# Splitting the expert weights and the query/key lengths into pieces, and reordering the head, in an eight-core audio tower

## The chip, the cores and the metric

The kernel runs on all 8 cores of one Trainium2 chip; each core works on 4 of the 32 batch elements and no data passes between cores. The metric is the device time in microseconds (us) of the slowest core. The engines of a core are called PE (matmuls; its weight loads are PEld), DVE (vector), ACT (scalar functions), POOL and SP (which issues most of the DMAs).

## The reference

For each batch element, a token filter, a cosine attention with a learned relative bias, and a mixture of eight experts follow each other:

```python
# tok: keep the 187 best of 375 tokens, in order of score, each times a sigmoid of its score
scores = einsum('bnf,fo->bn', inputs, score_proj)
_, top_idx = top_k(scores, N // 2)
h = take(inputs, top_idx) * sigmoid(take(scores, top_idx))
# attn (8 heads of 8), on layernorm(h)
qn = q / max(norm(q), 1e-12);  kn = k / max(norm(k), 1e-12)
attn = softmax(qn @ kn.T * exp(min(logit_scale, log 100)) + bias)
h = h + (attn @ v) @ proj_w.T + proj_b
# ffn (8 experts, 2 chosen), on layernorm(h), normed a second time with gamma and beta
logits = xn @ Wr + br;  w = softmax of the two largest, scattered to 8 columns
y = sum over e of w[e] * (gelu(xn @ W1[e] + b1[e]) @ W2[e] + b2[e])
return h + y
```

## The kernel before

Everything is written out by hand: each engine has its own list of instructions, and semaphores tie the lists together. An engine takes its own list strictly in order, so an instruction that waits holds all that stand behind it. A batch element is cut in two tiles of 94 tokens. The four elements are called 0 to 3.

**The head** (up to about 33 us) scores and ranks the tokens. `rank_column(b, c)` and `place_column(b, c)` on DVE make the one-hot matrices, `gather(b)` on PE picks the tokens with them, `gathered_tokens(b)` on ACT copies them to `hsel`. `moments`, `ln_step`, `ln_roots` and `normalise` are the layernorm, for elements 0 and 1 (group 0), then 2 and 3 (group 1). `queries_keys_values(b)` makes Q, K and V. `squares(b)` on ACT squares Q and K; `len_step(g, 0)` on DVE sums the squares over each head (the reduction into `len_v`), `len_step(g, 1)` scales them, `len_roots(g)` on ACT takes the logarithm and the exponential, `len_step(g, 2..4)` on DVE is one Newton step in three instructions, and `scale_heads(b)` on DVE makes `qn`. Each of these lengths steps handles the two elements of a group in one instruction. `high_parts`, `repeated_parts` (ACT) and `low_parts` (DVE for element 0, POOL for the others) split `qn` in two fp16 parts in `stack`, which `transpose_heads(b)` on PE turns; `queries_turned` (ACT) and `keys_turned` and `transposed_keys` (ACT and DVE) copy the result to `qT1` and `kT`. In the head PE has few matmuls of its own, and `keep_awake(n)` puts n matmuls of no use between them.

**Each element's attention** has eight steps. `row_max(b, n)` on PE makes logits of two heads and `split_max(b, n)` on DVE takes their row maxima into `stack`. `queries_less_max(b, g)` transposes the queries with the maxima of group g (it needs four maxima, or all eight), and ACT copies them to `qT2`; `logits(b, u)` on PE then makes the final logits and `exps(b, u)` on ACT takes the exponential. `weigh` multiplies by V. `attention_out`, `outputs_back`, `divide`, `normed_outputs`, `normed_out`, `project` and `add_attention` finish the element while the next one is under way.

**The expert weights** arrive by DMA, issued in the head by SP. The kernel keeps `w1` and the router's `wr` as pairs of fp16 parts: `high_weights()` on ACT makes the high parts of both and of the bias rows `b2hi`, `low_weights()` on DVE the low parts, `bias_rows()` on DVE the rows of `b2rows`. ACT runs `high_weights()` between `exps(2, 4)` and `normed_out(1)`, DVE runs the other two between `split_max(3, 1)` and `split_max(3, 2)`, and they wait on the same semaphore `experts_ready`, which ACT raises only with its last of three instructions. The maxima of element 3 are taken while element 2's logits are made.

**The experts** follow from about 80 us: `route`, `first`, `gelu`, `second` and the weighted sum.

Of the kernel before, what the change touches and what calls it, by code (L numbers as in the profile page):

```python
# [17 lines left out]
E, HID = 8, 128  # L18
# [4 lines left out]
TP, TC = 125, 3  # L23
# [18 lines left out]
NEWTON = 3  # L42
# [46 lines left out]
def audio_tower(nc, x, small, weights, row_params, experts, w1_twice, w2_rows, b2_twice, rel_log, out):  # L89
# [7 lines left out]
    with ctx:  # L97
# [6 lines left out]
        def sem(name):  # L104
# [137 lines left out]
            c_small c_weights c_rows m2b_scaled t1_act kT_zero low0_done sooner_done spare""".split()  # L242
# [11 lines left out]
         sooner_done, spare) = [S[n] for n in names]  # L254
# [125 lines left out]
        def _(act):  # L380
# [55 lines left out]
            def len_roots(g):  # L436

                b0, count = GROUPS[g]
# [145 lines left out]
            squares(0)  # L584
            squares(1)
            queries_keys_values(0)
            queries_keys_values(1)
            len_roots(0)
# [25 lines left out]
            len_roots(1)  # L614
# [32 lines left out]
            high_weights()  # L647
# [38 lines left out]
        def _(dve):  # L686
# [144 lines left out]
            def scale_heads(b):  # L831
                dve.wait_ge(len_steps, (2 + NEWTON) * (group_of(b) + 1))
# [823 lines left out]
```

## Time and profile before

| | |
|---|---|
| time before, median of 3 runs | 110.07 us (109.85 to 113.12) |
| the profiled execution's own time | 109.89 us |
| its span on the slowest core (core 6) | 108.2 us |
| spans of the eight cores | 106.2 to 108.2 us |
| mean granted TensorE clock of the cores | 0.959 to 0.975 |
| PE busy, DVE busy, ACT busy on core 6 | 94.0 us, 77.5 us, 58.9 us |

The time is that of the whole execution; the span runs from the first to the last instruction of a core, so 1.7 us lie around the span. PE's busy time includes the matmuls of no use in the head. The granted clock is a share of full speed: 1.00 is 2.4 GHz and 0.50 is 1.2 GHz.

### The profile page before, as it was taken

What the parts mean: (1) busy time and instruction counts of PE and PEld (TensorE: products, weight loads), DVE (VectorE), ACT (ScalarE), POOL (GpSimd) and SP (SyncE); (2) the same over time, 40 slices, a digit from 0 to 9 for tenths busy, and PEclk for the clock granted to TensorE, in tenths of its full rate; (3) what the DMA queues carried; (4) which work ended last, traced back from release to release, by engine and by line L of the source; (5) the groups of instructions that cost most, each with busy time, mean ns of one, the idle gap of its engine ahead of it and who ended that gap; (6) DMA issues with size and microseconds to landing.
All of it is one profiled execution on the core that took longest, in us unless ns stands there. A gap on an engine that the chain in (4) does not pass through costs nothing.

```text
span 108.2 us, 2549 instructions; the slowest of 8 cores (106.2 to 108.2 us)
## 1 busy us (share of the span) xinstructions
PE 94.0 (87%) x913; PEld 70.5 (65%) x913; DVE 77.5 (72%) x265; ACT 58.9 (54%) x157; POOL 20.9 (19%) x57
## 2 busy tenths in 40 slices
PE   1999998997989999968999943999798999999960
PEld 1765896996778766545855822645575688798750
DVE  5769969998898537654472567547776789999382
ACT  3982712543826766575876571125569765647130
POOL 7560300010040000030400000000000006678810
PEclk9999999999999999999999996569999999999996
DMA  2610340694000000000000000000000000000000
GB/s 45 108 51 2 88 85 0 169 279 174 0 3 0 0 6 0 0 3 0 0 6 0 0 0 0 6 0 0 0 0 6 0 3 0 9 15 16 17 13 14
DMA packets 4514, 3.02 MB, mean 28 GB/s; under 512 B 1251, under 2 KB 4243, under 8 KB 4501
## 3 DMA queue, kind: packets, MB, share of 16 engines
q1 hardware_dynamic: 4351, 2.81, 10.4%
q10 hardware_dynamic: 150, 0.04, 0.5%
q8 instruction: 7, 0.11, 0.5%
q14 instruction: 6, 0.05, 0.2%
HBM read 2.65 MB, written 0.21 MB: 26 GB/s over the span
## 4 chain that ended last, share of the span: by engine, by line
PE 60%; DVE 23%; ACT 7%; issue 5%; POOL 2%; ACTq 0%; POOLq 0%; DVEq 0%
PE s L1301 8%; PE s L1404 7%; PE s L1393 6%; PE s L1275 5%; PE s L1305 4%; PE s L1277 4%; DVE stack L864 4%; PE MB L1321 3%; PE s L1370 2%; PE s L1421 2%; PE s L1236 2%; PE s L1196 2%; DVE yw L981 2%; DVE n_z L911 2%; PE s L1285 1%
## 5 line engine op out<-in xcount | busy, mean ns | idle before, releaser
L864 DVE TENSOR_REDUCE stack<-s 94x2 f16<-94x374 f32 x32 | 17.0, 546 | 13.0 <-PE s L1277 12.8
L512 ACT ACTIVATE P<-s 94x376 f32<-94x376 f32 (+1 forms) x32 | 15.2, 478 | 15.9 <-PE s L1305 12.6
L1301 PE MATMUL s<-bias_k,flip 96*94 96x376 f16 (+1 forms) x64 | 16.7, 344 | 0.0
L372 POOL TENSOR_TENSOR yw<-yw 94x256 f32<-94x256 f32 (+2 forms) x18 | 9.1, 505 | 38.9 <-DVE yw L981 37.9
L1404 PE MATMUL s<-ident 128*128 128x128 f16 (+1 forms) x178 | 14.2, 236 | 2.3 <-POOL ident L318 2.3
L1404 PEld LDWEIGHTS s<-ident 128*128 128x128 f16 (+1 forms) x178 | 12.5, 109 | 3.5 <-POOL ident L318 2.3
L559 ACT ACTIVATE hT<-s,experts_p 128x188 f32<-128x188 f32 x32 | 11.2, 421 | 3.5 <-PE s L1370 3.4
L1275 PE MATMUL s<-bias_q,flip 96*94 96x374 f16 x32 | 11.3, 352 | 1.3 <-ACT qT L492 0.6
L1277 PE MATMUL s<-kT,qT 128*94 128x374 f16 x32 | 10.9, 341 | 0.0
L1305 PE MATMUL s<-qT,kT 128*94 128x188 f16 (+1 forms) x64 | 10.9, 252 | 0.0
L1305 PEld LDWEIGHTS s<-qT,kT 128*94 128x94 f16 (+1 forms) x64 | 8.3, 129 | 2.9
L1393 PE MATMUL s<-w,hT 128*94 128x64 f32 x96 | 10.0, 249 | 0.0
L1393 PEld LDWEIGHTS s<-w,hT 128*94 128x94 f32 x96 | 8.8, 162 | 1.4 <-issue 1.1
L1301 PEld LDWEIGHTS s<-bias_k,flip 96*94 96x94 f16 (+1 forms) x64 | 7.1, 132 | 2.5 <-issue 0.6
L1321 PE MATMUL MB<-P,V 93*32 93x188 f32 (+1 forms) x128 | 8.3, 345 | 0.0
L1370 PE MATMUL s<-xsT,w1s 128*128 128x188 f16 x64 | 7.8, 245 | 0.3 <-ACT hT L559 0.3
L351 POOL TENSOR_TENSOR stack<-qn,stack 94x128 f16<-94x128 f32 x6 | 2.4, 424 | 27.4 <-ACT stack L479 27.4
L1275 PEld LDWEIGHTS s<-bias_q,flip 96*94 96x94 f16 x32 | 4.1, 127 | 4.3 <-issue 1.6
L1370 PEld LDWEIGHTS s<-xsT,w1s 128*128 128x128 f16 x64 | 5.1, 101 | 1.4 <-ACT hT L559 0.7
L743 DVE SCALAR_TENSOR_TENSOR flags<-s,sc,before 125x375 f16<-125x375 f32 x9 | 5.2, 605 | 0.4 <-PE s L1196 0.3
L505 ACT ACTIVATE qT<-s 128x188 f16<-128x188 f16 x8 | 2.6, 322 | 5.1 <-PE s L1285 5.0
L1285 PE MATMUL s<-ident,stack 94*128 94x94 f16 x16 | 2.1, 222 | 3.3 <-DVE stack L864 3.2
(189 smaller groups left out, 173.0 us busy)
## 6 DMA issues: line engine op xcount, KB each, us to landing
bias_k<-bias_scratch SPq DMA_DIRECT2D x2, 423.0 KB, 6.7
w1raw<-w_twice_dram SPq DMA_DIRECT2D x1, 512.0 KB
bias_q<-bias_scratch SPq DMA_DIRECT2D x1, 421.5 KB, 4.8
X<-in_x_dram SPq DMA_DIRECT2D x4, 90.0 KB, 3.6
w<-w_rows_dram SPq DMA_DIRECT2D x1, 256.0 KB, 6.2
out_dram<-yo SPq DMA_DIRECT2D x4, 23.5 KB
out_dram<-yo SPq DMA_DIRECT2D x4, 23.2 KB
w_all<-weights_dram SPq DMA_DIRECT2D x1, 65.0 KB
```

The costliest lines, as they stand in the source:

```text
L372: nc.gpsimd.tensor_tensor(yw[:, m, 0:half, :], yw[:, m, 0:half, :], yw[:, m, half:2 * half, :], ALU.add).then_inc(y_sum, 1)
L512: nc.scalar.activation(P[0:rows, pair, 2 * k:2 * k + 2, :].rearrange("p j l -> p (j l)"), s2[0:rows, 512 * k:512 * k + 2 * LQ], ACT.Exp, s ...
L559: nc.scalar.activation(hT[:, e, 2 * b:2 * b + 2, :].rearrange("p t l -> p (t l)"), layer1[n % 4][:, 0:LQ], ACT.Gelu, bias=b1c[:, e:e + 1], ...
L864: nc.vector.tensor_reduce(stack[:, b, half, 0, 2 * j:2 * j + 2, 24:25], s1[0:HALF, 512 * (n % 2):512 * (n % 2) + 2 * NSEL].rearrange("p (h ...
L1275: mm(o.rearrange("p (h m) -> p h m", h=2), flip16[:, :], bias_q[:, 2 * j:2 * j + 2, shear:shear + NSEL], start=True, stop=False)
L1277: mm(o.rearrange("p (h m) -> p h m", h=2), qT1[:, b, g, half * HALF:(half + 1) * HALF], kT[:, b, g, hh:hh + 2, 0:NSEL], start=False, stop= ...
L1301: mm(s2[0:rows, at:at + 2 * LQ].rearrange("p (h l) -> p h l", h=2), flip16[:, 0:rows], bias_k[:, part, h0:h0 + 2, shear:shear + LQ], start ...
L1305: last = mm(s2[0:rows, at + j * LQ:at + (j + 1) * LQ], kT[:, b, g, 2 * k + j, tile * HALF:tile * HALF + rows], qT2[:, g, :], start=False, ...
L1321: last = mm(MB[QW * hh:QW * hh + QW, g * LQ:(g + 1) * LQ], V[0:rows, b, tile, 4 * g + hh, :], P[0:rows, u, hh, :], start=tile == 0, stop=t ...
L1370: last = mm(layer1[n % 4][:, 0:LQ], w1s[:, e, part, :], xsT[:, 2 * b:2 * b + 2, :].rearrange("p t l -> p (t l)"), start=part == 0, stop=pa ...
L1393: last = mm(o[:, (e - at) * C:(e - at + 1) * C], hT[:, e, m, :], w2[:, e, :], start=False, stop=True, skip_group_check=True)
L1404: mm(bank[:, 0:128], operand[:, :], operand[:, :], start=True, stop=True)
```

## The change

The lengths of elements 0 and 1 are no longer computed together: a table `LENGTHS` has element 0 alone, element 1 alone, then elements 2 and 3, and `len_step` and `len_roots` index it. `scale_heads` waits for its own entry. The expert weights are split elsewhere and in pieces: `high_weights()` (w1 and wr only) stands on ACT just ahead of the first `queries_less_max(0, 0)`, `high_biases()` (b2hi) between `exps(1, 3)` and `exps(1, 4)`; `low_weights(half)` does four experts at a time, on DVE before and after `split_max(1, 2)`; `bias_rows()` stands before `split_max(3, 0)`. Three semaphores take the place of one. The head is reordered on PE, ACT and DVE: `gather(3)` moves from before `transpose_heads(0)` to before `row_max(0, 2)`, fewer matmuls of no use stand between `gather(2)` and `transpose_heads(0)`, and the placing of element 3 on DVE comes after both `scale_heads`. Two small moves are made in element 1: `queries_turned(2)` and `keys_turned(2)` go ahead of `exps(1, 3)` and `high_parts(2)` ahead of `exps(1, 1)` on ACT. `transpose_tokens(1)` and `normed_tokens(1)` come one step later.

```diff
 GROUPS = ((0, 2), (2, 2))
+LENGTHS = ((0, 1), (1, 1), (2, 2))
@@ ACT
             def len_roots(g):
-                b0, count = GROUPS[g]
+                b0, count = LENGTHS[g]
@@ ACT
                 act.wait_ge(c_moe, 16 * 3)
                 nc.scalar.activation(w1s[:, :, 0, :], w1raw[:, :, :], ACT.Copy, scale=WSCALE)
-                nc.scalar.activation(wrs[:, 0, :], wr_raw, ACT.Copy, scale=WSCALE)
-                nc.scalar.activation(b2hi[:, :], b2raw[:, :], ACT.Copy).then_inc(experts_ready, 1)
+                nc.scalar.activation(wrs[:, 0, :], wr_raw, ACT.Copy, scale=WSCALE).then_inc(experts_ready, 1)
+
+            def high_biases():
+
+                nc.scalar.activation(b2hi[:, :], b2raw[:, :], ACT.Copy).then_inc(b2_done, 1)
@@ ACT
+            ln_roots(1)
+            high_weights()
 
             queries_less_max(0, 0)
@@ ACT
             exps(1, 0)
-            exps(1, 1)
             high_parts(2)
             repeated_parts(2)
+            exps(1, 1)
             exps(1, 2)
             attention_out(0)
+            queries_turned(2)
             queries_less_max(1, 1)
+            keys_turned(2)
             exps(1, 3)
-            queries_turned(2)
-            keys_turned(2)
+            high_biases()
             exps(1, 4)
@@ ACT
             exps(2, 4)
-            high_weights()
             normed_out(1)
@@ DVE
             def scale_heads(b):
-                dve.wait_ge(len_steps, (2 + NEWTON) * (group_of(b) + 1))
+                dve.wait_ge(len_steps, (2 + NEWTON) * (min(b, 2) + 1))
@@ DVE
+            def low_weights(half):
+
+                if half == 0:
+                    dve.wait_ge(experts_ready, 1)
+                    nc.vector.scalar_tensor_tensor(wrs[:, 1, :], wr_raw, WSCALE, wrs[:, 0, :], ALU.mult, ALU.subtract)
+                e = slice(half * E // 2, (half + 1) * E // 2)
+                nc.vector.scalar_tensor_tensor(w1s[:, e, 1, :], w1raw[:, e, :], WSCALE, w1s[:, e, 0, :], ALU.mult,
+                                               ALU.subtract).then_inc(low_done, 1)
@@ DVE
             split_max(3, 1)
-            low_weights()
-            bias_rows()
             split_max(3, 2)
@@ PE
             queries_keys_values(1)
-            keep_awake(4)
             gather(2)
-            keep_awake(46)
-            gather(3)
-            keep_awake(2)
+            keep_awake(22)
             transpose_heads(0)
             keep_awake(12)
...
             row_max(0, 0)
-            keep_awake(4)
+            keep_awake(10)
             row_max(0, 1)
-            keep_awake(6)
+            gather(3)
             row_max(0, 2)
```

On DVE, around the maxima of element 3 (the reductions `stack<-s`), the weights stand in the list like this before:

```order
L864 TENSOR_REDUCE stack<-s 94x2 x3
L872 RECIPROCAL rz<-MB 94x16
L874 TENSOR_TENSOR on<-MB,rz 94x128
L864 TENSOR_REDUCE stack<-s 94x2
L996 SCALAR_TENSOR_TENSOR w1s<-w1raw,w1s 128x8x128
L997 SCALAR_TENSOR_TENSOR wrs<-experts_p,wrs 128x8
L1003 TENSOR_SCALAR b2raw<-b2raw,ident 2x512
L1005 SCALAR_TENSOR_TENSOR b2rows<-b2hi,part_sign,b2raw 2x512
L864 TENSOR_REDUCE stack<-s 94x2 x2
```

and like this now:

```order
L871 TENSOR_REDUCE stack<-s 94x2 x2
L1012 TENSOR_SCALAR b2raw<-b2raw,ident 2x512
L1014 SCALAR_TENSOR_TENSOR b2rows<-b2hi,part_sign,b2raw 2x512
L871 TENSOR_REDUCE stack<-s 94x2
L879 RECIPROCAL rz<-MB 94x16
L881 TENSOR_TENSOR on<-MB,rz 94x128
L871 TENSOR_REDUCE stack<-s 94x2 x3
```

The weights are gone from between `split_max(3, 1)` and `split_max(3, 2)`, and only the two bias instructions stand there, one maximum earlier.

On ACT, from the copy of element 0's turned queries (`qT`) to the first copy of `queries_less_max` (the last `qT` here), the list before was:

```order
L492 ACTIVATE qT<-s 128x376
L500 ACTIVATE kT<-MA 32x2x188 x2
L432 ACTIVATE ln_y<-mv,eps 94x4
L434 ACTIVATE ln_y<-ln_y 94x4
L479 ACTIVATE stack<-qn 94x32x8
L486 ACTIVATE stack<-qn 94x2x8x8 x2
L505 ACTIVATE qT<-s 128x188
```

and it is now:

```order
L494 ACTIVATE qT<-s 128x376
L502 ACTIVATE kT<-MA 32x2x188 x2
L427 ACTIVATE hsel<-MB 94x128
L481 ACTIVATE stack<-qn 94x32x8
L488 ACTIVATE stack<-qn 94x2x8x8 x2
L434 ACTIVATE ln_y<-mv,eps 94x4
L436 ACTIVATE ln_y<-ln_y 94x4
L567 ACTIVATE w1s<-w1raw 128x8x128
L568 ACTIVATE wrs<-experts_p 128x8
L507 ACTIVATE qT<-s 128x188
```

The two weight instructions stand directly ahead of the first `queries_less_max` copy, behind the layernorm roots of the second group, which now come after element 1's parts.

On DVE in the head, from the sum of element 0's lengths to `qn` of element 1, the list was:

```order
L816 TENSOR_REDUCE len_v<-sq 94x64
L823 SCALAR_TENSOR_TENSOR len_v<-len_v,qk_inv 94x64
L743 SCALAR_TENSOR_TENSOR flags,rank<-MB,sc,before 125x375 x2
L767 SCALAR_TENSOR_TENSOR len_t<-qk_factor 94x64
L769 TENSOR_TENSOR len_t<-len_t,len_v 94x64
L771 SCALAR_TENSOR_TENSOR qk_factor<-len_t,qk_factor 94x64
L834 TENSOR_TENSOR qn<-qkv,qk_factor 94x256
L750 TENSOR_SCALAR onehot<-place,rank,gate 125x188
L844 TENSOR_TENSOR stack<-qn,stack 94x2x8x8 x2
L750 TENSOR_SCALAR onehot<-place,rank,gate 125x188 x2
L834 TENSOR_TENSOR qn<-qkv,qk_factor 94x256
```

and its beginning, up to the copy of element 0's turned keys, now is:

```order
L823 TENSOR_REDUCE len_v<-sq 94x32
L830 SCALAR_TENSOR_TENSOR len_v<-len_v,qk_inv 94x32
L750 SCALAR_TENSOR_TENSOR flags,rank<-MB,sc,before 125x375
L774 SCALAR_TENSOR_TENSOR len_t<-qk_factor 94x32
L776 TENSOR_TENSOR len_t<-len_t,len_v 94x32
L778 SCALAR_TENSOR_TENSOR qk_factor<-len_t,qk_factor 94x32
L841 TENSOR_TENSOR qn<-qkv,qk_factor 94x256
L823 TENSOR_REDUCE len_v<-sq 94x32
L830 SCALAR_TENSOR_TENSOR len_v<-len_v,qk_inv 94x32
L851 TENSOR_TENSOR stack<-qn,stack 94x2x8x8 x2
L750 SCALAR_TENSOR_TENSOR flags,rank<-MB,sc,before 125x375
L864 COPY kT<-MA 32x2x188 x2
```

Element 0's lengths are half as wide, one ranking less stands before them, and the one-hot columns of element 3 (`onehot`) have moved behind element 1's `qn`.

## Rows read from the trace of the kernel before

**Rows 1.** The page: its first line, and the granted clock in 40 slices.

```profile
span 108.2 us, 2549 instructions; the slowest of 8 cores (106.2 to 108.2 us)
PEclk9999999999999999999999996569999999999996
```

**Rows 2.** Windows of core 6: length, busy by engine, PE clock, DMA.

```profile
66.76:74.97 8.21, 8.21 (x58) 4.54 (x58) 4.17 (x20) 2.35 (x7) 0.00 (x0) 0.66 0.01 2
58.72:66.76 8.04, 4.64 (x40) 3.69 (x37) 5.04 (x11) 4.29 (x11) 0.00 (x0) 0.92 0.00 0
53.10:58.72 5.62, 5.62 (x63) 3.13 (x60) 2.70 (x6) 3.67 (x9) 0.00 (x0) 1.00 0.02 3
```

**Rows 3.** PE in order of time, 62 to 67 us: start, duration, [idle before].

```profile
62.01 0.32 PE L1277 MATMUL s<-kT,qT 128*94 128x374 f16 x1
...
63.43 0.55 PE L1344 MATMUL MB<-w_all,onT 65*94 65x64 f32 x4 [0.61 <-ACT onT L526]
66.76 0.34 PE L1285 MATMUL s<-ident,stack 94*128 94x94 f16 x2 [2.79 <-DVE stack L864]
```

**Rows 4.** DVE in order of time, 59 to 66 us.

```profile
59.83 0.55 DVE L864 TENSOR_REDUCE stack<-s 94x2 f16<-94x374 f32 x1 [1.98 <-PE s L1277]
...
63.20 1.23 DVE L996 SCALAR_TENSOR_TENSOR w1s<-w1raw,w1s 128x1024 f16<-128x1024 f32 x1 [1.58 <-ACT b2hi L567]
...
64.54 0.47 DVE L1003 TENSOR_SCALAR b2raw<-b2raw,ident 2x512 f32<-2x512 f32 x1
...
65.72 0.99 DVE L864 TENSOR_REDUCE stack<-s 94x2 f16<-94x374 f32 x2
```

**Rows 5.** ACT in order of time, 61 to 63 us.

```profile
61.51 1.04 ACT L565 ACTIVATE w1s<-w1raw 128x1024 f16<-128x1024 f32 x1
62.46 0.20 ACT L566 ACTIVATE wrs<-experts_p 128x8 f16<-128x8 f32 x1
62.56 0.61 ACT L567 ACTIVATE b2hi<-b2raw 2x512 f16<-2x512 f32 x1
```

**Rows 6.** DVE in order of time, 20 to 30 us (the head).

```profile
20.19 0.95 DVE L750 TENSOR_SCALAR onehot<-place,rank,gate 125x188 f32<-125x188 f32 x3
21.35 0.68 DVE L816 TENSOR_REDUCE len_v<-sq 94x64 f32<-94x512 f32 x1 [0.21 <-ACT sq L463]
...
24.02 0.42 DVE L834 TENSOR_TENSOR qn<-qkv,qk_factor 94x256 f32<-94x256 f32 x1
...
29.08 1.00 DVE L864 TENSOR_REDUCE stack<-s 94x2 f16<-94x374 f32 x2
```

**Rows 7.** ACT in order of time, 20 to 33 us (the head).

```profile
20.29 0.38 ACT L463 ACTIVATE sq<-s 94x256 f32<-94x256 f32 x1 [0.98 <-PE s L1236]
...
32.13 0.33 ACT L505 ACTIVATE qT<-s 128x188 f16<-128x188 f16 x1 [1.97 <-PE s L1285]
```

**Rows 8.** PE in order of time, 21 to 32 us (the head).

```profile
21.96 2.73 PE L1404 MATMUL s<-ident 128*128 128x128 f16 x46
...
26.87 0.33 PE L1255 MATMUL s<-ident,stack 94*128 94x94 f16 x4
...
31.83 0.26 PE L1285 MATMUL s<-ident,stack 94*128 94x94 f16 x2 [0.30 <-DVE stack L864]
```

**Rows 9.** Core 5's window of 26 to 28 us (columns as in 2).

```profile
26.00:28.00 2.00, 1.77 (x29) 1.39 (x25) 1.45 (x7) 1.75 (x5) 0.00 (x0) 1.00 0.21 77
```

**Rows 10.** DVE in order of time, 36 to 41 us (element 0's second half).

```profile
36.76 1.00 DVE L864 TENSOR_REDUCE stack<-s 94x2 f16<-94x374 f32 x2 [1.16 <-PE s L1277]
...
40.09 0.68 DVE L816 TENSOR_REDUCE len_v<-sq 94x64 f32<-94x512 f32 x1 [1.00 <-ACT sq L463]
```

**Rows 11.** PE and ACT in order of time, 46 to 50 us (element 1).

```profile
46.64 0.34 PE L1255 MATMUL s<-ident,stack 94*128 94x94 f16 x4 [0.43 <-POOL stack L351]
...
49.72 0.36 PE L1275 MATMUL s<-bias_q,flip 96*94 96x374 f16 x1 [0.48 <-ACT kT L500]
...
47.81 0.48 ACT L512 ACTIVATE P<-s 93x376 f32<-93x376 f32 x1 [0.22 <-PE s L1305]
```

More of the change, by code:

```diff
@@ L241, in audio_tower @@
             gelu_done y_ready y_read y_sum y_out h_copied y_last out_done half_ready half_weighed
-            c_small c_weights c_rows m2b_scaled t1_act kT_zero low0_done sooner_done spare""".split()
+            c_small c_weights c_rows m2b_scaled t1_act kT_zero low0_done sooner_done low_done
+            b2_done b2_masked spare""".split()
         S = {n: sem(n) for n in names}
@@ L253, in audio_tower @@
          half_ready, half_weighed, c_small, c_weights, c_rows, m2b_scaled, t1_act, kT_zero, low0_done,
-         sooner_done, spare) = [S[n] for n in names]
+         sooner_done, low_done, b2_done, b2_masked, spare) = [S[n] for n in names]
         gates = (gates0, gates1, gates2)
@@ L1060, in _ @@
             scale_heads(0)
-            place_column(3, 0)
+            len_step(1, 0)
+            len_step(1, 1)
             low_parts(0)
-            place_column(3, 1)
-            place_column(3, 2)
-            scale_heads(1)
-            moments(2)
+            rank_column(3, 1)
             for hh in range(2):
                 transposed_keys(0, hh)
+            for n in range(2, 2 + NEWTON):
+                len_step(1, n)
+            scale_heads(1)
+            rank_column(3, 2)
+            for c in range(TC):
+                place_column(3, c)
+            split_max(0, 0)
+            moments(2)
+            split_max(0, 1)
+            split_max(0, 2)
+            split_max(0, 3)
             moments(3)
             ln_step(1, 0)
-            split_max(0, 0)
-            split_max(0, 1)
+            split_max(0, 4)
             for n in range(1, 1 + NEWTON):
                 ln_step(1, n)
-            split_max(0, 2)
-            split_max(0, 3)
             normalise(1)
-            split_max(0, 4)
             split_max(0, 5)
@@ L1087, in _ @@
             split_max(1, 1)
+            low_weights(0)
             split_max(1, 2)
-            len_step(1, 0)
-            len_step(1, 1)
+            low_weights(1)
+            len_step(2, 0)
+            len_step(2, 1)
             split_max(1, 3)
             for n in range(2, 2 + NEWTON):
-                len_step(1, n)
+                len_step(2, n)
             split_max(1, 4)
@@ L1114, in _ @@
             split_max(2, 7)
+            bias_rows()
             split_max(3, 0)
@@ L1466, in _ @@
             row_max(0, 6)
-            transpose_tokens(1)
             logits(0, 1)
@@ L1471, in _ @@
             queries_less_max(0, 1)
+            transpose_tokens(1)
             logits(0, 3)
@@ L1568, in _ @@
             pe.wait_ge(c_moe2, 16)
-            pe.wait_ge(experts_ready, 4)
+            pe.wait_ge(experts_ready, 1)
+            pe.wait_ge(low_done, 2)
+            pe.wait_ge(b2_masked, 2)
             pe.wait_ge(t1_out, 2 * B)
```

31 lines of the change are left out of this document (12 added, 19 removed).

## The prediction, made before the result was known

> **What bounds the kernel now.** I read the page first: its strip of granted clocks is full everywhere except for four slices, 65 to 76 us [rows 1]. So there is one place where something goes wrong, and the rest of the views are read around it. The windows between successive `queries_less_max` transposes show what it costs. The half element that ends at 58.72 us takes 5.62 us, all of it PE work at full clock; the next takes 8.04 us with PE busy for 4.64 us; the one after takes 8.21 us with PE always busy, but at a mean clock of 0.66 [rows 2]. PE in order of time says why: it does nothing between `project(1)` and 66.76 us, 2.79 us long, and waits for a maximum of DVE; a shorter wait of 0.61 us for ACT's copy lies just ahead [rows 3]. DVE in turn waits 1.58 us for ACT's `b2hi`, then works on the weights until 65.72 us [rows 4], and ACT had started its weight work only at 61.51 us [rows 5]. The chain here is ACT weights, DVE weights, two maxima, PE. Elsewhere in the attention PE is nearly always busy, and in the head DVE is.
>
> **What the weights' removal from element 2 is worth.** Without them `split_max(3, 2)` follows `split_max(3, 1)` at about 61.6 us, and `split_max(3, 3)` follows its matmul, which runs at 62.01 us and takes 0.32 us [rows 3]: with about 0.55 us for a maximum [rows 4] it is done at about 62.8 us. ACT's `normed_out(1)` starts when its matmuls are done, near 62.0, and `project(1)`, now queued behind `logits(2, 6)` only, ends near 62.95. So the transpose that started at 66.76 us can start at about 63.0 us: 3.8 us. PE work of the window is then 4.3 us, which agrees with the 4.64 us busy of rows 2 less overlap with the low clock at its end. Next, PE does not go idle for 2.79 us, so the cause that I see for the low clock is gone: the rows show clock 1.00 up to the idle stretch and half clock after it. The window 66.76 to 74.97 then costs what the one of the same content cost a half element earlier, 5.62 us in place of 8.21 us: 2.6 us [rows 2]. The two windows differ in their tail of PE work by little, and DVE's extra work in it, the moments of the second norm, fits, since DVE is busy for 4.17 us there and would still have 1.4 us free. Together 6.4 us.
>
> **Where the weight work goes.** `bias_rows` takes 1.2 us (64.54 to 65.72) [rows 4] and lands ahead of `split_max(3, 0)`, before which DVE was idle for 1.98 us [rows 4]: hidden, with 0.8 us to spare; without that cover it would delay the first maximum of element 3 by 1.2 us. `b2hi` costs 0.61 us of ACT [rows 5] ahead of `exps(1, 4)`, an exponential that now comes early (below): hidden by what that gives. `low_weights` is 1.23 us for w1 [rows 4], as two halves about 0.7 us each, and the small `wr` about 0.16 us. DVE is idle for 1.16 us ahead of one pair of maxima and for 1.00 us ahead of the third group's length sum [rows 10], and the two halves stand between these: hidden. `high_weights` is the piece that is not: 1.04 us and 0.20 us, together 1.15 us in ACT's list [rows 5], directly ahead of the first `queries_less_max` copy, for which PE's first real logits wait. Its DMA is no obstacle: on core 5, the latest, transfers still run at a share of 0.21 between 26 and 28 us and nothing of weight follows [rows 9], while ACT comes to these instructions near 31 us.
>
> **The head.** Does its new order pay for that 1.15 us? I laid the lists end to end with the durations of the trace. `squares(0)` ends at 20.67 us [rows 7]. DVE's reduction of one element: 0.68 us for 512 numbers in each row; the smallest DVE instructions here take about 0.15 us, so half as many numbers take an estimated 0.42 us. Scaling, 0.18, brings it to 21.3; the two roots on ACT to 21.9, the Newton step to 22.55, `qn` of element 0 to 22.98, where it ended at 24.44 [rows 6]: 1.5 us earlier. With `gather(3)` out of the way, and 22 matmuls of no use for 46 (2.73 us) [rows 8], `transpose_heads(0)` starts at about 24.1 us in place of 26.87 [rows 8]. But DVE's list is full. After `qn(0)` stand element 1's sums, low parts, one ranking, `kT`, a Newton step, `qn(1)`, another ranking and 0.95 us of one-hot columns [rows 6] before the first maximum, which so starts at 27.5, not 29.08 [rows 6]. Moments of element 2 and three more maxima end at 30.05; the transpose `queries_less_max(0, 0)` can start on PE at about 30.2 in place of 31.83 [rows 8]. Its copy on ACT stands behind the second `ln_roots`, which now waits for the moments of element 3 (taken after the fourth maximum, to 30.7), and behind the weights: 30.7 + 0.5 + 1.15 makes 32.3 us, against 32.13 us before [rows 7]. So the head's 1.6 us are spent by the time the copy is reached. The logits behind it go a little sooner, since the filler ahead of them is already done, and `transpose_tokens(1)` moves behind them. I take 0.2 us of gain. The bounds are 1.3 us of gain (if the roots and weights hide in ACT's idle 1.97 us [rows 7]) and 1.0 us of loss (if the late `gather(3)` makes the moments of element 3 a full microsecond later).
>
> Splitting the lengths also adds instructions: five of DVE and two of ACT, and one DVE instruction for w1. The rows say that a sum over half the numbers should cost 0.42 us and not 0.34. The Trainium skill (VectorE: DVE Perf Modes, the TRN2 errata section) speaks against such a split: many small tiles pay, each for itself, a latency that one large tile pays once. By that rule the pieces cost more than their share, which my 0.42 us has in it already; taken at the full cost of the wide instruction, 0.22 for each small one, it would take 0.2 us more from the head.
>
> **Element 1.** PE waited 0.43 us for POOL's low parts at 46.64 us and 0.48 us for ACT's `kT` at 49.72 us [rows 11]. `high_parts(2)` now comes before `exps(1, 1)`, in ACT's gap, so `transpose_heads(2)` starts with no wait, and `queries_turned(2)` and `keys_turned(2)` no longer wait behind `exps(1, 3)` (at 47.81 us, 0.48 long) [rows 11]. `kT` is then complete at about 48.6, and the row at 49.72 starts at 48.65: 1.05 us. `exps(1, 3)` slips to about 48.6 and `b2hi` follows to 49.5, just as the logits for `exps(1, 4)` are ready. If these delay PE instead, the gain is 0; at best it is 1.3 us.
>
> **Sum.** 3.8 + 2.6 + 0.2 + 1.05 = 7.65 us. Against the profiled execution's 109.89 us (span 108.2) that gives 102.2 us, a span near 100.6; the median of the runs before is 110.07, so it is a run like the others. I predict 102.2 us.
>
> **Rivals.**
> - *The head pays.* The price of `high_weights` and of a late `gather(3)` shows in full: 1.0 us lost in the head in place of 0.2 gained, and half of element 1's gain goes: 103.9 us. For it: DVE is the fuller engine in the head, and the copy stands behind three things in ACT's list. Against it: each is a microsecond or less, and ACT had 1.97 us free there [rows 7].
> - *The clock falls elsewhere.* The head has fewer matmuls of no use and PE now waits more than 1 us for the first copy to `qT2`. A half-clock stretch like the one seen costs 2.6 us [rows 2]: 104.8 us. Against it: the waits of PE near 46 to 50 us left the clock at 1.00 [rows 1]. The Trainium skill (TensorE: Matmul & The Clock Gate, Part 1) states that the throttled clock is the default and activity lifts it; by that rule taking filler out of the head is a risk, and this rival is what it would do.
> - *The head gains in full:* the weights hide on ACT, 101.1 us.
> - *Slower.* The clock falls in the head for want of filler and does not come back for most of elements 0 and 1, where PE is busy nearly all of the time, so each microsecond of full-clock work costs one more. More than 7.65 us of PE work would have to run at half clock, some 15 us of elapsed time, against 5.5 seen; at 9 us of such work the time is 111.2 us. For it: only that filler is removed; against it: low clock ended by itself as soon as PE was kept busy [rows 1].
>
> **Chances.** The forecast as laid out (101.6 to 103.0) 0.58, the head pays 0.20, the clock falls once 0.10, the head gains in full 0.08, slower 0.03, and 0.01 for a gain within 2%. About 2%, or 2.2 us, is what a measurement of this kernel can tell from no change. The range from 100.7 to 104.9 us takes in the first four. Faster by over 2%: 0.95; within 2%: 0.02; slower: 0.03.
>
> **What the changed profile would show.** PEclk full in all slices but the last; no idle time of PE over 1 us between 36 and 75 us; the window between the two `queries_less_max` of element 3 near 5.6 us; `bias_rows` with DVE idle both before and after it; `transpose_heads(0)` near 24.1 us; the first `queries_less_max` copy near 32.3 us, right behind `wrs`. The prediction is wrong if ACT reaches the weights before their DMA is in, if a new wait of PE on DVE or ACT appears in element 2 once the stall is gone, or if the clock falls in another place.

## The result, and the profile after

The changed kernel takes **103.45 us** (median of 4 runs, 103.21 to 106.41) and the kernel before, on the same chip, 110.14 us (median of 4 runs, 109.85 to 113.12). The ratio is **0.9394, with a 95% interval of 0.9361 to 0.9426**: 6.1% or 6.7 us faster. The forecast was 102.2 us with a range of 100.7 to 104.9; the time lies 1.25 us above the forecast and inside the range.

In some executions of these kernels one core's span is some 3 us longer than the others', and the ratios leave such executions out; the profiled one of the changed kernel (106.41 us) is of that kind, since its core 2 starts `xn`, the layernorm's last step, 3.4 us later than core 0. So I read core 6, the core that the rows of before come from, and give core 0 where it is used.

The page of the changed kernel, its first line and the granted clock in 40 slices:

```profile
span 104.7 us, 2500 instructions; the slowest of 8 cores (100.5 to 104.7 us)
PEclk9999999999999999999999999999999999999996
```

The three low slices in the middle of [rows 1] (6, 5 and 6) are gone; the last slice, the end of the kernel, is 6 in both. The windows between successive `queries_less_max` of core 6 in the changed kernel, columns as in [rows 2]; the first one is the head, from the start of `xn` to `queries_less_max(0, 1)`:

```profile
16.77:34.93 18.16, 14.45 (x154) 11.65 (x153) 17.09 (x64) 9.93 (x30) 1.56 (x6) 1.00 0.38 93
34.93:41.47 6.54, 6.48 (x55) 4.58 (x55) 4.18 (x9) 4.30 (x12) 0.00 (x0) 1.00 0.01 3
41.47:46.30 4.83, 4.83 (x51) 3.36 (x52) 3.34 (x9) 3.09 (x11) 1.16 (x4) 1.00 0.00 0
46.30:52.09 5.79, 5.07 (x48) 3.87 (x46) 3.53 (x9) 5.34 (x15) 1.16 (x4) 1.00 0.00 1
...
57.72:61.97 4.25, 4.25 (x41) 3.63 (x37) 2.84 (x7) 2.55 (x8) 0.00 (x0) 1.00 0.00 0
61.97:67.60 5.63, 5.63 (x61) 3.23 (x60) 4.14 (x20) 2.66 (x8) 0.00 (x0) 1.00 0.01 3
```

And the four of core 6 before that answer to the first four of these:

```profile
17.43:35.66 18.23, 16.40 (x188) 13.74 (x187) 16.55 (x59) 9.10 (x27) 1.57 (x6) 1.00 0.33 93
35.66:41.55 5.89, 5.83 (x50) 4.12 (x51) 2.92 (x6) 3.83 (x11) 0.00 (x0) 1.00 0.01 3
41.55:46.98 5.43, 4.99 (x50) 3.33 (x51) 3.34 (x9) 3.70 (x13) 1.16 (x4) 1.00 0.00 0
46.98:53.10 6.12, 5.08 (x49) 3.82 (x46) 3.62 (x9) 4.35 (x13) 1.16 (x4) 1.00 0.00 1
```

Set side by side, with the last two windows of before from [rows 2], this is the account of core 6. It runs from the start of `xn`, which comes 0.66 us earlier on this core after than before: it starts at a different time on every core of one execution (16.50 to 17.65 us after, core 2 aside), and the order of the lists differs only behind it.

| window | before | after | gain |
|---|---|---|---|
| `xn` to `queries_less_max(0, 1)` | 18.23 | 18.16 | 0.07 |
| to (1, 0) | 5.89 | 6.54 | −0.65 |
| to (1, 1), then to (2, 0) | 5.43, 6.12 | 4.83, 5.79 | 0.93 |
| to (2, 1) | 5.62 | 5.63 | −0.01 |
| to (3, 0): the stall | 8.04 | 4.25 | 3.79 |
| to (3, 1): half clock before | 8.21 | 5.63 | 2.58 |
| sum | 57.54 | 50.83 | 6.71 |

**The stall** has gone entirely. PE in order of time on core 6 of the changed kernel (start, duration, [idle before]), which answers to [rows 3]:

```profile
61.48 0.33 PE L1317 MATMUL s<-qT,kT 128*93 128x188 f16 x2
61.64 0.47 PE L1356 MATMUL MB<-w_all,onT 65*94 65x64 f32 x4
61.97 0.26 PE L1297 MATMUL s<-ident,stack 94*128 94x94 f16 x2
```

`project(1)` and the transpose stand back to back, with none of the 0.61 and 2.79 us of idle time. What was put in other places is hidden there. DVE on core 6, first in element 0's second half, which answers to [rows 10], then ahead of element 3's first maximum:

```profile
36.68 1.00 DVE L871 TENSOR_REDUCE stack<-s 94x2 f16<-94x374 f32 x2 [1.81 <-PE s L1289]
...
37.67 0.68 DVE L1006 SCALAR_TENSOR_TENSOR w1s<-w1raw,w1s 128x512 f16<-128x512 f32 x1
...
38.93 0.68 DVE L1006 SCALAR_TENSOR_TENSOR w1s<-w1raw,w1s 128x512 f16<-128x512 f32 x1
40.01 0.68 DVE L823 TENSOR_REDUCE len_v<-sq 94x64 f32<-94x512 f32 x1 [0.40 <-ACT sq L465]
...
56.76 0.46 DVE L1012 TENSOR_SCALAR b2raw<-b2raw,ident 2x512 f32<-2x512 f32 x1
57.26 0.74 DVE L1014 SCALAR_TENSOR_TENSOR b2rows<-b2hi,part_sign,b2raw 2x512 f16<-2x512 f16 x1
58.82 0.55 DVE L871 TENSOR_REDUCE stack<-s 94x2 f16<-94x374 f32 x1 [0.82 <-PE s L1289]
```

Both halves of `w1s` end with DVE still waiting for ACT 0.40 us, and the bias rows with DVE waiting 0.82 us for PE: 1.36 and 1.20 us of work for which nobody waits any longer.

**The head** gave nothing. DVE, ACT and PE in order of time on core 6 of the changed kernel, which answer to [rows 6], [rows 7] and [rows 8]:

```profile
20.09 0.41 DVE L823 TENSOR_REDUCE len_v<-sq 94x32 f32<-94x256 f32 x1
...
21.95 0.42 DVE L841 TENSOR_TENSOR qn<-qkv,qk_factor 94x256 f32<-94x256 f32 x1
...
27.21 0.54 DVE L871 TENSOR_REDUCE stack<-s 94x2 f16<-94x374 f32 x1
```

```profile
30.57 0.30 ACT L434 ACTIVATE ln_y<-mv,eps 94x4 f32<-94x4 f32 x1 [1.33 <-DVE mv L767]
30.90 0.21 ACT L436 ACTIVATE ln_y<-ln_y 94x4 f32<-94x4 f32 x1
31.02 1.04 ACT L567 ACTIVATE w1s<-w1raw 128x1024 f16<-128x1024 f32 x1
31.96 0.19 ACT L568 ACTIVATE wrs<-experts_p 128x8 f16<-128x8 f32 x1
32.06 0.30 ACT L507 ACTIVATE qT<-s 128x188 f16<-128x188 f16 x1
```

```profile
23.40 0.34 PE L1267 MATMUL s<-ident,stack 94*128 94x94 f16 x4 [0.95 <-DVE stack L851]
...
30.13 0.25 PE L1297 MATMUL s<-ident,stack 94*128 94x94 f16 x2
...
32.42 0.52 PE L1313 MATMUL s<-bias_k,flip 96*94 96x376 f16 x2 [1.05 <-ACT qT L507]
...
34.93 0.26 PE L1297 MATMUL s<-ident,stack 94*128 94x94 f16 x2 [0.21 <-DVE stack L871]
35.14 0.69 PE L1236 MATMUL MB<-ident,xn 94*64 94x94 f32 x4
```

Counted from `xn`, `transpose_heads(0)` comes 2.8 us earlier than before (6.63 in place of 9.44 us), the first maximum 1.2 us (10.44 and 11.65), `queries_less_max(0, 0)` 1.0 us (13.36 and 14.40), and `queries_less_max(0, 1)` 0.07 us. The lead has drained away by then: the moments of elements 2 and 3, some 1.3 us of DVE's list (0.60 and 0.71 us on core 0), stood ahead of the first maximum and now stand among the maxima. Behind (0, 1) stand four fp32 transposes of tokens (L1236, 0.69 us) that before lay ahead of it; now they lie in a stretch where PE is busy for 6.48 of 6.54 us.

### The profile page after: what moved, and what is told of

The parts are those of the page before. It is cut to its first block, busy times and chain, and to the rows that moved or that the text cites. A ratio compares the mean times of both kernels' runs of the same rounds, so it can differ in the third digit from the quotient of the medians.

```text
span 104.7 us, 2500 instructions; the slowest of 8 cores (100.5 to 104.7 us)
## 1 busy us (share of the span) xinstructions
PE 92.8 (89%) x883; PEld 70.4 (67%) x883; DVE 78.2 (75%) x271; ACT 59.2 (57%) x159; POOL 20.9 (20%) x57
## 4 chain that ended last, share of the span: by engine, by line
PE 59%; DVE 25%; ACT 6%; issue 6%; POOL 1%; DVEq 0%; POOLq 0%; ACTq 0%
PE s L1313 8%; PE s L1416 7%; PE s L1405 6%; PE s L1287 5%; PE s L1317 4%; PE s L1289 4%; PE MB L1333 3%; PE s L1433 3%; PE s L1382 2%; PE MA L1225 2%; DVE stack L871 2%; DVE xn L814 2%; DVE flags L750 2%; DVE yw L988 2%; DVE n_z L918 2%
## 5 line engine op out<-in xcount | busy, mean ns | idle before, releaser
L1313 PE MATMUL s<-bias_k,flip 96*94 96x376 f16 (+1 forms) x64 | 15.7, 325 | 1.1 <-ACT qT L507 1.1
L1416 PE MATMUL s<-ident 128*128 128x128 f16 (+1 forms) x148 | 13.5, 257 | 2.3 <-POOL ident L320 2.3
L1416 PEld LDWEIGHTS s<-ident 128*128 128x128 f16 (+1 forms) x148 | 12.0, 122 | 3.3 <-POOL ident L320 2.3
L1287 PE MATMUL s<-bias_q,flip 96*94 96x374 f16 x32 | 10.6, 332 | 0.9 <-ACT kT L502 0.6
L1317 PE MATMUL s<-qT,kT 128*94 128x188 f16 (+1 forms) x64 | 10.4, 243 | 0.0
L1289 PE MATMUL s<-kT,qT 128*94 128x374 f16 x32 | 10.3, 323 | 0.0
L1317 PEld LDWEIGHTS s<-qT,kT 128*94 128x94 f16 (+1 forms) x64 | 7.8, 122 | 2.4
L988 DVE TENSOR_TENSOR yw<-s,wfull 94x512 f32<-94x512 f32 (+1 forms) x6 | 3.8, 638 | 1.4 <-PE s L1405 1.4
L1333 PEld LDWEIGHTS MB<-P,V 93*32 93x32 f32 (+1 forms) x128 | 2.7, 108 | 2.6 <-issue 1.0
```

Source lines behind the costliest of these rows:

```text
L1287: mm(o.rearrange("p (h m) -> p h m", h=2), flip16[:, :], bias_q[:, 2 * j:2 * j + 2, shear:shear + NSEL], start=True, stop=False)
L1289: mm(o.rearrange("p (h m) -> p h m", h=2), qT1[:, b, g, half * HALF:(half + 1) * HALF], kT[:, b, g, hh:hh + 2, 0:NSEL], start=False, stop= ...
L1313: mm(s2[0:rows, at:at + 2 * LQ].rearrange("p (h l) -> p h l", h=2), flip16[:, 0:rows], bias_k[:, part, h0:h0 + 2, shear:shear + LQ], start ...
L1317: last = mm(s2[0:rows, at + j * LQ:at + (j + 1) * LQ], kT[:, b, g, 2 * k + j, tile * HALF:tile * HALF + rows], qT2[:, g, :], start=False, ...
L1333: last = mm(MB[QW * hh:QW * hh + QW, g * LQ:(g + 1) * LQ], V[0:rows, b, tile, 4 * g + hh, :], P[0:rows, u, hh, :], start=tile == 0, stop=t ...
L1416: mm(bank[:, 0:128], operand[:, :], operand[:, :], start=True, stop=True)
```

## The experiments

Two theories stood after this comparison. **A**: the weights in element 2 caused the stall, the stall caused the half clock, their removal is all of the gain, and the new head earns nothing. **B**: the new head earns about 1.5 us and only so pays for the weights that now stand in it. All kernels ran beside the kernel before on their chip (110.1 to 110.2 us), so the ratios can be compared.

**1. The weights' new places alone.** The kernel before, with only this:

```diff
 ACT   repeated_parts(1)
+      high_weights()
 ACT   exps(1, 3)
+      high_biases()
 ACT   exps(2, 4)
-      high_weights()
 DVE   split_max(1, 1)
+      low_weights(0)
       split_max(1, 2)
+      low_weights(1)
 DVE   split_max(2, 7)
+      bias_rows()
 DVE   split_max(3, 1)
-      low_weights()
-      bias_rows()
```

> The kernel before with the weights' pieces moved to their new places and nothing else (head, lengths and element 1's order as before). Theory A (the weights' removal from element 2 is all of the gain, and the new head earns nothing): the stall of 3.8 us and the half clock of 1.6 to 2.6 us go, the weight work hides in ACT's 1.97 us of idle time before the first queries_less_max copy, so 103.9 to 104.7 us. Theory B (the new head gains about 1.5 us and only so pays for the weights in it): here the weights in the head are not paid for, and the time is 105.2 us or more.

Measured: 105.28 us, ratio 0.9561 (0.9534 to 0.9589). The stall is gone (4.25 us) and so is the half clock behind it (5.63 us), but 1.8 us of the gain is missing. It sits in element 1, where `high_biases()` now stands ahead of `queries_turned(2)`. PE on core 0 of this kernel, and two windows of it:

```profile
48.15 0.36 PE L1283 MATMUL s<-bias_q,flip 96*94 96x374 f16 x1 [1.07 <-ACT qT L493]
48.35 0.32 PE L1285 MATMUL s<-kT,qT 128*94 128x374 f16 x1
49.15 0.36 PE L1283 MATMUL s<-bias_q,flip 96*94 96x374 f16 x1 [0.48 <-ACT kT L501]
```

```profile
46.00:50.40 4.40, 2.85 (x20) 1.83 (x18) 2.33 (x6) 2.73 (x7) 0.00 (x0) 0.89 0.01 2
50.40:54.40 4.00, 4.00 (x32) 3.33 (x31) 1.29 (x3) 2.29 (x8) 1.16 (x4) 0.69 0.01 4
```

The wait for `qT` is 1.07 us, with 0.48 us more for `kT`, and the clock falls: 0.69 in the second window. The window from (1, 1) to (2, 0) takes 8.15 us on cores 0, 2, 3 and 6 and 6.63 us on the others, against 6.12 before, though the two waits are the same to 0.01 us on all eight. So a second half-clock stretch, worth 1.5 us on four cores, came up where the first was removed. The time is one that B had named (105.2 us or more), but not for B's reason: `queries_less_max(0, 1)` comes 18.23 to 18.24 us after `xn` on all cores, as before, so the weights cost the old head nothing. Neither theory had foreseen the second stretch.

**2. The same, with the biases one place on.** Kernel 1, and:

```diff
 ACT   exps(1, 3)
-      high_biases()
 ACT   queries_turned(3)
+      high_biases()
```

> weights_only with b2hi moved from behind exps(1, 3) to behind queries_turned(3), out of ACT's way to the copies for which PE waits in element 1. Theory E (b2hi in the old order of element 1 lengthens PE's waits there by 0.5 us, and this is what lets the clock fall on five of the eight cores of weights_only): the window between the second transpose of element 1 and the first of element 2 goes from 6.63 or 8.15 us back to 6.12 us on all cores, the clock stays at 1.00, and the time is 103.5 to 104.0 us. Rival (the clock falls from the sum of small waits whatever b2hi does): some cores still show over 7 us in that window, and the time is 104.8 us or more.

Measured: 103.61 us, ratio 0.9404 (0.9376 to 0.9433). The window is 6.12 us on all cores at clock 1.00, PE's wait for `qT` back at 0.56 us. The clock had fallen on four cores of kernel 1, not on the five that the expectation names. With the weights moved and nothing else, the kernel is as fast as the whole change (ratios 0.9404 and 0.9394). So moving the weights is enough for all of the 6.7 us, if `b2hi` is put where PE does not wait for it. The change itself puts `b2hi` one place earlier, and there the other edits are not worth nothing: without them, in experiment 1, the time is 1.8 us longer.

**3. The stall kept, PE kept busy in it.** The kernel before, and:

```diff
 PE    project(1)
+      keep_awake(44, bank=MA)
       queries_less_max(3, 0)
```

> The kernel before with 44 matmuls of no use (about 2.5 us at full clock) ahead of queries_less_max(3, 0), in the time in which PE waits for DVE's weights. Theory A, the idle PE is what lowers the clock: the stall stays, the half clock goes, 107.6 to 108.5 us, and the window between the two queries_less_max of element 3 takes 5.6 us. Rival, the clock falls for another reason: 110.1 us and the window stays above 7 us.

Measured: 107.54 us, ratio 0.9766 (0.9740 to 0.9792). Core 0, PE around the filler and the two windows:

```profile
63.61 0.55 PE L1344 MATMUL MB<-w_all,onT 65*94 65x64 f32 x4 [0.61 <-ACT onT L526]
63.99 2.62 PE L1404 MATMUL MA<-ident 128*128 128x128 f16 x44
66.94 0.26 PE L1285 MATMUL s<-ident,stack 94*128 94x94 f16 x2 [0.33 <-DVE stack L864]
```

```profile
58.91:66.94 8.03, 7.09 (x84) 6.11 (x80) 5.04 (x11) 4.28 (x11) 0.00 (x0) 1.00 0.01 2
66.94:72.58 5.64, 5.63 (x59) 3.24 (x59) 3.99 (x20) 2.36 (x7) 0.00 (x0) 1.00 0.00 0
```

The stall is as long as before (8.03 against 8.04 us), but the half clock is gone on all eight cores. This shows that the idle time caused the low clock, and it prices the two parts apart: 2.7 us for the clock (110.2 to 107.54), and 3.9 us more for the stall (107.54 to the 103.61 us of experiment 2).

**4. The changed kernel with the weights back in element 2.**

```diff
 ACT   ln_roots(1)
-      high_weights()
 ACT   exps(1, 3)
-      high_biases()
 ACT   exps(2, 4)
+      high_weights()
+      high_biases()
 DVE   split_max(1, 1)
-      low_weights(0)
       split_max(1, 2)
-      low_weights(1)
 DVE   split_max(2, 7)
-      bias_rows()
 DVE   split_max(3, 1)
+      low_weights(0)
+      low_weights(1)
+      bias_rows()
```

> The changed kernel with the weights (still in pieces) back in their old places in element 2. Both theories: the stall comes back with the half clock. Theory A: 108.8 to 109.6 us, since the head without the weights gains about 0.7 us and element 1's moves 0.9 us against before. Theory B: 107.6 us or less, the head gaining 1.5 us or more.

Measured: 111.56 us (111.15 to 111.65, 5 runs), against 110.2 for the kernel before; I give no ratio and read it by its windows. Core 0:

```profile
58.09:65.56 7.47, 4.64 (x40) 3.69 (x37) 5.02 (x12) 4.29 (x11) 0.00 (x0) 0.95 0.00 0
65.56:75.72 10.16, 10.16 (x59) 5.01 (x59) 5.33 (x25) 2.54 (x7) 0.00 (x0) 0.50 0.01 2
```

and PE at the end of its stall:

```profile
65.56 0.34 PE L1297 MATMUL s<-ident,stack 94*128 94x94 f16 x2 [2.22 <-DVE stack L871]
```

The stall is shorter than before, PE idle for 2.22 us in place of 2.79, but the half clock lasts longer: 10.16 us on core 0 (10.15 or 10.16 on cores 2, 3 and 4), 7.14 to 8.28 us on the others. So the price of the low clock is not one number: for the same work at full clock, 5.63 us, it was 1.5, 2.6 or 4.5 us. On core 0 another 0.5 us follows: from the window's end to the span's end it takes 33.7 us, and 33.2 us on core 6. Both theories expected less than 110 us. With the 8.21 us of core 6 before, and without that tail, the time would be about 109.1 us (an estimate: 111.56 less 1.95 and 0.5), which lies in A's range of 108.8 to 109.6 and above B's 107.6.

This kernel also settles **who sets the head**. No weights stand ahead of the first `queries_less_max` copy, and that copy comes 14.25 us after `xn` on core 0, in place of 15.32 us in the changed kernel. `queries_less_max(0, 1)` comes at 18.16 us in place of 18.19, and on core 6 at 18.16 us in both. PE on core 0 says why; where it waited 1.06 us for the copy and 0.21 us for a maximum, it now waits 0.40 us and then

```profile
35.27 0.26 PE L1297 MATMUL s<-ident,stack 94*128 94x94 f16 x2 [0.65 <-DVE stack L871]
```

both for DVE. The weights on ACT, which I had put on the path, cost nothing there.

**5. DVE made fuller in the head.** The changed kernel, and two clears of a buffer (94x512 each) that keep DVE busy for 1.03 us together, ahead of the one-hot columns of element 3:

```diff
 DVE   rank_column(3, 2)
+      for m in range(2):
+          nc.vector.memset(yw[:, m, 0:E, :].rearrange("p e d -> p (e d)"), 0.0)
       for c in range(TC):
           place_column(3, c)
```

> The changed kernel with two fills of 512 numbers in each of 94 rows added to DVE's list ahead of the one-hot columns of element 3; they change no result. If the new head is bound by DVE, the second queries_less_max of element 0 comes later by all of what they take (an estimated 0.6 to 1.2 us for both); if ACT or PE bounds it, by less than 0.3 us.

Measured, one execution: 104.61 us. On cores 0, 3 and 6 `queries_less_max(0, 1)` moved from `xn` + 18.19 to `xn` + 19.06: 0.87 of 1.03 us. On the five others it moved to 20.0 to 20.3 us. The page of the slowest core, 4, and two of its windows say why:

```profile
PEclk9999999999957999999999999999999999999995
```

```profile
27.00:30.00 3.00, 2.26 (x16) 1.97 (x17) 2.64 (x10) 0.56 (x3) 0.00 (x0) 0.77 0.03 5
30.00:33.00 3.00, 3.00 (x30) 2.55 (x28) 2.02 (x8) 0.88 (x6) 1.16 (x4) 0.66 0.01 3
```

PE's wait ahead of `gather(3)` has grown from 0.68 to 1.58 us, on all eight cores, and on five of them the clock fell within some 2 us of its end; on cores 0, 3 and 6 it stayed at 1.00 with the same wait.

**6. The same with filler in PE's two waits**, 14 more matmuls of no use ahead of `transpose_heads(0)` and 24 ahead of `gather(3)`:

```diff
 PE    gather(2)
-      keep_awake(22)
+      keep_awake(36)
...
       row_max(0, 1)
+      keep_awake(24)
       gather(3)
```

> dve_extra with 14 more matmuls of no use ahead of transpose_heads(0) and 24 ahead of gather(3), in PE's waits. Two of the three cores of dve_extra that were read had half clock for part of the head. If the wait of PE causes that, all cores show clock 1.00 in the head, and the second queries_less_max comes 19.1 us after the start of the layernorm's last step on all cores, in place of 19.1 to 20.3; the time falls by 0.2 us or nothing, since the cores end close together. If not, cores at 20 us or more remain.

Measured, one execution: 104.28 us, clock 1.00 throughout the head, and (0, 1) at `xn` + 19.04 to 19.06 on all eight cores. With the clock out of the way, the two clears move the head by 0.87 us, on every core. That is all of what they add to DVE's list: neighbours in it overlap, and the first maximum too starts 0.88 us later (`xn` + 11.35 in place of 10.47 on core 0), not 1.03. So DVE bounds the head. That the clock then stayed at 1.00 on all eight cores points to PE's waits as the cause of its fall in experiment 5, from one execution of each.

**7. The changed kernel with the token transposes back** at their old place:

```diff
 PE    row_max(0, 6)
+      transpose_tokens(1)
...
       queries_less_max(0, 1)
-      transpose_tokens(1)
 ACT   exps(0, 1)
+      normed_tokens(1)
       exps(0, 2)
       queries_less_max(0, 1)
-      normed_tokens(1)
```

> The changed kernel with transpose_tokens(1) and normed_tokens(1) one step earlier, where they were before; the new head, the split lengths and all else stay. Theory C (the new head gains nothing up to the second queries_less_max of element 0, because DVE is full, and the 0.6 us lost after it are the moved token transposes alone): the window from that transpose to the next shrinks from 6.54 to 5.9 us and the time is 102.7 to 103.0 us. Theory D (the loss comes from the new head or from low_weights on DVE in that window): no change, 103.4 us.

Measured: 102.97 us, ratio 0.9348 (0.9323 to 0.9374). On core 0 the window from (0, 1) to (1, 0) is back at 5.90 us (6.54 in the changed kernel), and (0, 1) comes at `xn` + 18.45 (18.19):

```profile
35.79:41.69 5.90, 5.84 (x50) 4.13 (x51) 4.18 (x9) 3.83 (x11) 0.00 (x0) 1.00 0.01 3
```

0.65 won, 0.26 given back, so the later place costs 0.39 us net. Without the move the new head would be 0.2 us behind the old one at (0, 1) (18.45 against 18.23).

**8. The old head, with the weights' places and element 1's order of the changed kernel.** Kernel 1, and:

```diff
 ACT   exps(1, 0)
-      exps(1, 1)
       high_parts(2)
       repeated_parts(2)
+      exps(1, 1)
       exps(1, 2)
       attention_out(0)
+      queries_turned(2)
       queries_less_max(1, 1)
+      keys_turned(2)
       exps(1, 3)
       high_biases()
-      queries_turned(2)
-      keys_turned(2)
       exps(1, 4)
```

> The changed kernel with the head, the lengths and the place of transpose_tokens(1) of before; the weights' new places and the two moves in element 1 stay. Theory A: about 0.9 us under weights_only by the moves in element 1, 102.8 to 103.3 us, so somewhat faster than the changed kernel (103.45). Theory B: slower than the changed kernel, 104.3 us or more.

Measured: 102.7 us in two of its four executions, 105.8 us in the other two; ratio 0.9330 (0.9295 to 0.9365). A had said 102.8 to 103.3 us, B 104.3 or more. It is 0.7 us faster than the changed kernel; the intervals of the two ratios just touch, but the windows agree: at least 0.64 us less from (0, 1) to (1, 0) on every core. Without the new head and the split lengths, `queries_less_max(0, 1)` comes 18.24 us after `xn` on core 0, as before (18.23).

**9. `kT` ahead of the copy.** PE in element 1 of the changed kernel still waits for `kT` on core 6:

```profile
48.72 0.36 PE L1287 MATMUL s<-bias_q,flip 96*94 96x374 f16 x1 [0.62 <-ACT kT L502]
```

Kernel 8, and:

```diff
 ACT   queries_turned(2)
+      keys_turned(2)
       queries_less_max(1, 1)
-      keys_turned(2)
```

> old_head with the copy of keys_turned(2) ahead of queries_less_max(1, 1) on ACT. PE waits 0.62 us there for kT. If that wait is the bound of the window, it falls by 0.3 to 0.45 us and the time is 102.3 us; if the queries' copy is as urgent, the time stays at 102.7 us.

Measured: 102.62 us, ratio 0.9315 (0.9291 to 0.9339). The wait falls to 0.40 us and the window from (1, 1) to (2, 0) from 5.81 to 5.62 us on core 6: 0.19 us, less than I expected. The two ratios alone, 0.9330 and 0.9315, could not tell this from nothing.

**10. The split lengths alone.** Kernel 9, and the lengths of elements 0 and 1 summed, rooted and stepped apart, as in the change, with the old order of the rest of the head:

```diff
+LENGTHS = ((0, 1), (1, 1), (2, 2))
 ACT   queries_keys_values(0)
+      len_roots(0)
       queries_keys_values(1)
-      len_roots(0)
 ACT   repeated_parts(0)
+      len_roots(1)
 DVE   scale_heads(0)
+      len_step(1, 0)
+      len_step(1, 1)
       low_parts(0)
       place_column(3, 1)
       place_column(3, 2)
+      for n in range(2, 2 + NEWTON):
+          len_step(1, n)
       scale_heads(1)
```

> keys_first (the old head, the weights and element 1 in their new order) with the lengths of elements 0 and 1 summed and rooted apart, as in the change, but DVE's and PE's order of the head otherwise as before. If the split of the lengths is worth something by itself, the second queries_less_max of element 0 comes earlier than 18.23 us after the start of the layernorm's last step, and the time is under 102.4 us. If DVE is full there, five more DVE instructions of 0.2 to 0.4 us, for two whose reduction shrinks by 0.27 us, leave it the same or up to 0.6 us later: 102.6 to 103.2 us.

Measured: **102.30 us**, ratio 0.9290 (0.9270 to 0.9309), the best of all, ahead of the changed kernel by 1.15 us. Its ratio and that of kernel 9 overlap; the windows do not, since (0, 1) comes at `xn` + 17.87 to 17.89 on all eight cores, and at 18.23 to 18.25 in kernel 9. Core 0, from `xn` to (0, 1), and the core 0 window of the kernel before, of the same content:

```profile
16.45:34.33 17.88, 16.18 (x187) 13.69 (x186) 16.94 (x64) 10.55 (x31) 1.57 (x6) 1.00 0.36 95
```

```profile
16.76:34.99 18.23, 16.45 (x188) 13.73 (x187) 16.55 (x59) 9.09 (x27) 1.57 (x6) 1.00 0.43 93
```

DVE does 0.39 us more work in five more instructions and is done 0.35 us sooner, because an earlier `qn` takes away waits that DVE had: on core 0 before, four of 0.19 to 0.48 us, 1.15 us together, and here one of 0.27 us. Of the two outcomes that I had written down it is the first; the second, that a full DVE leaves nothing to gain, did not come.

## Why the prediction was right, and which step failed

The sum was 7.65 us and core 6 gained 6.71. The time, 103.45 us, lies outside the band that I gave the chance of 0.58 (101.6 to 103.0) and short of the 103.9 us of "the head pays"; it is inside the range because the range takes in the rivals. Term by term:

- **The stall, 3.8 us: right** (3.79). So was its mechanism, and the transpose follows `project(1)` directly.
- **The half clock, 2.6 us: right for core 6** (2.58), and its cause, the idle PE, is shown by experiment 3. I read its place a little wide: low are three slices, 65 to 73 us, and the fourth is the kernel's end. And where I wrote that it "ended by itself as soon as PE was kept busy", [rows 2] already say otherwise: PE was busy for all of 8.21 us there, at a mean clock of 0.66. It is one of several prices, as experiments 1 and 4 show: on core 0 the same stretch cost 1.6 us before (7.23 us in place of 5.63). The slowest core sets the metric, and core 6 was one of the dearest.
- **Element 1, 1.05 us: right in kind, 0.93 measured.** The wait for POOL's low parts went, and so did a wait for `qT` that I had not counted:

```profile
48.72 0.36 PE L1275 MATMUL s<-bias_q,flip 96*94 96x374 f16 x1 [0.56 <-ACT qT L492]
```

  The wait for `kT`, which I had put at nothing, is 0.62 us, longer than the 0.48 us of before; `queries_less_max(1, 1)` stands ahead of it on ACT, and experiment 9, which takes that away, leaves 0.40 us. So the size is near partly by luck: one wait stayed and another that I had overlooked went. The term also missed its second value: the new order keeps the clock up. Moving `b2hi` ahead of `queries_turned(2)` in the old order costs 1.7 us (105.28 against 103.61 us).
- **The head, 0.2 us of gain: this is the step that failed.** Core 6 lost 0.58 us, 0.07 gained up to (0, 1) and 0.65 lost behind it. The 0.65 is the token transposes, a move that I named ("`transpose_tokens(1)` moves behind them") and priced at nothing. They left a stretch in which they hold (0, 1) up by 0.26 us for one where PE is the bound and they cost their full 0.65 us; experiment 7 shows both numbers. My two bounds, 1.3 of gain and 1.0 of loss, hold the value.
- **The mechanism in the head was wrong too.** I had the 1.15 us of weights on ACT as "the piece that is not" hidden. The copy did come late (32.72 us where I said 32.3, brought to core 6's old start), and PE waited 1.05 us for it, but (0, 1) was not held by it: without the weights (0, 1) is 0.03 us earlier or none. What binds is DVE's list, which on core 0 waits only once, for 0.16 us, between `xn` and (0, 1); experiments 4, 5 and 6 show it. My reading of DVE as full was right, and I then let ACT decide.
- **The parts ahead of that were near.** Brought to core 6's old start (+0.66 us), `qn(0)` ended at 23.03 (22.98 said), `transpose_heads(0)` started at 24.06 (24.1), the first maximum at 27.87 (27.5), and `queries_less_max(0, 0)` at 30.79 (30.2).

The rest of the 1.25 us: 0.94 is the difference of the two sums, and 0.25 is the start, since I subtracted from 109.89 us and the kernel before took 110.14 beside the changed one. The measured gain, 6.69 us, is that of core 6 (6.71).

Of the **rivals**, "the head pays" (103.9 us) describes best what happened in size, though by the tokens and not by the weights, and element 1 kept its gain. "The clock falls elsewhere" did not happen in the changed kernel, yet it was nearer than its chance of 0.10 says: it happened in experiments 1 and 5, with waits of 1.07 and 1.58 us. The four chances for a gain of over 2% add up to 0.96, and I wrote 0.95.

**The rule on small tiles.** The length sum over half the numbers took 0.41 us ([rows 6] have 0.68 for the whole), and a step on 94x32 numbers 0.19 us where one on 94x64 takes 0.22. So two halves cost 1.2 to 1.7 times the whole. The Trainium skill (VectorE: DVE Perf Modes, the TRN2 errata section) says that many small tiles pay a latency each that one large tile pays once, and the trace agrees: the second of two half sums adds 0.14 us (0.82 against 0.68). It does not follow that the split loses: experiment 10 gained 0.35 us with it, since DVE had been waiting.

What stays open: experiments 8 to 10 do not say why the new head is 0.3 us slower up to (0, 1) than the old order with the same split (`xn` + 18.19 against 17.88 on core 0). DVE runs 64 instructions in both and is busy for 17.11 and 16.94 us. One piece of it is in the order: between `gate` and the first one-hot column of element 2, which reads it, before and in experiment 10 stands a ranking that is not tied to it, and from the start of `gate` to the next start it takes 0.10 to 0.11 us; in the new head the column follows directly, and it takes 0.30 us. I did not add up the rest. Also open is why the same waits cost the clock on some cores of an execution and not on others.

## What to carry to other kernels

- Where work is moved off a stall, price its new place by the engine that is busy there: the same four transposes cost 0.26 us in a stretch where PE also waited for others, and 0.65 us where PE was the bound.
- In a stage with two suspects ahead of one wait, the list that has no idle time is the bound, not the one whose instruction is last before the wait. Add a microsecond to one of them and see what moves.
- Removing the longest stall of PE also removes the low clock that it brings, but new waits of 1 us or more can bring it back elsewhere, on some cores and not on others (experiments 1 and 5), and need not (the changed kernel waits 1.05 us in its head at clock 1.00). Some filler matmuls in the wait show whether that is what happened.

## What the runs showed of the hardware

- The low clock came after waits of PE as short as 1.07 and 0.48 us a microsecond apart, on four cores of eight, with waits alike to 0.01 us on all (experiment 1). The same kernel, in the same execution, ran at either of its two levels.
- How long it lasted differed as much. The half element behind the stall, 5.63 us at 2.4 GHz, took 7.14, 8.21 and 10.16 us on cores 6, 1 and 0 in one execution (experiment 4), where 10.16 us is a mean clock of 0.50, half of full speed throughout. The Trainium skill (TensorE: Matmul & The Clock Gate, Part 1) states that the throttled clock is the default and that activity lifts it. That agrees with experiments 3 and 6, where filler kept the clock at 1.00. In experiment 4 PE was busy for all of that half element, and on cores 0, 2, 3 and 4 the clock stayed low to its end all the same (10.16 of 10.16 us busy, clock 0.50, on core 0); there the measurement decides.
- Four fp32 transposes of 94x94 took 0.49 us of PE before and 0.69 us after, and lengthened the busy stretch by 0.65 us.
- Neighbours in DVE's list can overlap: the one-hot columns of element 3 start 0.29 us apart on core 0 of the changed kernel and take 0.37 us each, and two clears that were busy for 1.03 us moved what stood behind them by 0.88 us (experiment 6).
